# First stage of a graph and mixer layer kernel: x asked for in parts of 1, 2, 4 and then 7 blocks, weights asked for first, table work placed between the first blocks

## What was changed

x is loaded in 9 parts of 1, 2, 4 and six times 7 blocks. ACT issues the six weight loads first, on three semaphores of two loads each, and the nine other loads in threes at the end of turns 0, 1 and 2. SP issues part 0 of x first, then the loads of the ends, parts 1 and 2, the six copies of the edge lists (which ACT issued before) and part 3. On DVE the counting stands behind `normal(0)`, the step tables in turn 2, the copy of the turned table in turn 5; on PE the sum of the counts stands behind the projection of block 0, the turning of the table behind that of block 3. `spreads(g)` of the parts of 7 stands at the turn 5 blocks ahead of the part's first (3 for part 3), `invert(g)` two turns later, and `root(g)` between them, now behind XT and ahead of the five copies. POOL's first three additions stand between its gathers.

```diff
-    PARTS = 7
-    each = NB // PARTS
+    sizes = [1, 2, 4] + [7] * (NB // 7 - 1)
+    PARTS = len(sizes)
+    begin = [sum(sizes[:g]) for g in range(PARTS + 1)]
+    part = [g for g in range(PARTS) for _ in range(sizes[g])]
+    ahead = [max(3, begin[g] - 5) if g > 2 else g - 1 for g in range(PARTS)]
...
         @block.sync
+            rows(0)
             sp.wait_ge(end_set, 1)
...
-            rows(0)
-            sp.wait_ge(wp_in, 16 * 6)
             rows(1)
+            rows(2)
+            sp.dma_start(m.dst_rows[0:FULL, :], a.dst[0:cut].rearrange("(t p) -> t p", p=P)).then_inc(e_in, 16)
+            sp.dma_start(m.src_rows[0:FULL, :], a.src[0:cut].rearrange("(t p) -> t p", p=P)).then_inc(e_in, 16)
...
+            rows(3)
...
-                if s % 4 == 1 and s // 4 + 2 < PARTS:
-                    rows(s // 4 + 2)
+                if s % 4 == 1 and s // 4 + 4 < PARTS:
+                    rows(s // 4 + 4)
...
         @block.gpsimd
             for r in range(SROWS):
...
-            pool.wait_ge(w_in, 16 * 9)
-            for b in range(NB):
...
+                if r == 1:
+                    pool.wait_ge(w_in, 16 * 9)
+                if 1 <= r <= 3:
+                    base(r - 1)
+            for b in range(3, NB):
+                base(b)
...
         @block.scalar
-            act.dma_start(m.dst_rows[0:FULL, :], a.dst[0:cut].rearrange("(t p) -> t p", p=P)).then_inc(e_in, 16)
-            act.dma_start(m.src_rows[0:FULL, :], a.src[0:cut].rearrange("(t p) -> t p", p=P)).then_inc(e_in, 16)
...
-                act.dma_start(out, src, allow_slow_non_contiguous=True).then_inc(wp_in, 16)
+                act.dma_start(out, src, allow_slow_non_contiguous=True).then_inc(wp_in[n // 2], 16)
...
+            def roots_at(s):
+                for g in range(1, PARTS):
+                    if s == ahead[g] + (g > 2):
+                        root(g)
...
                     nc.scalar.activation(XT[:, u, :, :], PX[:, u, 0:D].rearrange("p (k t) -> p k t", k=2), ACT.Copy).then_inc(xt_made, 1)
+                roots_at(s)
...
-                if s % 5 == 2 and s // 5 + 1 < PARTS:
-                    root(s // 5 + 1)
+                for k in range(3 * s, 3 * s + 3):
+                    if k < 9:
+                        load_behind(k)
...
         @block.tensor
-            pe.wait_ge(counted, 1)
             pe.wait_ge(made, 12)
-            nc.tensor.matmul(PX[:, 0, 0:NB], m.ones[:, :], CUT, start=True, stop=True).then_inc(counted, 1)
-            pe.wait_ge(tab_known, 1)
-            nc.tensor.transpose(PX[0:TABS * SROWS, 1, 0:P], TABF.rearrange("p k r -> p (k r)"), m.ident[:, :]).then_inc(tab_turned, 1)
+            def early(b):
+                if b == 0:
+                    pe.wait_ge(counted, 1)
+                    nc.tensor.matmul(PX[:, 0, D:D + NB], m.ones[:, :], CUT, start=True, stop=True).then_inc(counted, 1)
+                if b == 3:
+                    pe.wait_ge(tab_known, 1)
...
-                    if b == 0:
-                        pe.wait_ge(tiles_known, 1)
-                    if b == 1:
+                    if b == 2:
+                        pe.wait_ge(counted, 3)
+                    if b == 5:
                         pe.wait_ge(tab_made, 1)
...
                     ins.then_inc(done, 1)
+                    early(b)
...
         @block.vector
                 if real(s):
                     normal(s)
-                if s % 5 == 1 and s // 5 + 1 < PARTS:
-                    spreads(s // 5 + 1)
-                if s % 5 == 3 and s // 5 + 1 < PARTS:
-                    invert(s // 5 + 1)
+                if s == 2:
+                    step_tables()
+                for g in range(1, PARTS):
+                    if s == ahead[g]:
+                        spreads(g)
+                    if s == ahead[g] + 2 * (g > 2):
+                        invert(g)
+                if s == 0:
+                    rows_before()
+                if s == 5:
+                    tables_out()
```

More of the change, by code:

```diff
@@ L213, in _ @@
                              allow_slow_non_contiguous=True).then_inc(end_in, 16)
[L214 to L222, removed]
-            rows(0)
-            sp.wait_ge(wp_in, 16 * 6)
-            rows(1)
+            rows(1)
+            rows(2)
+            cut = FULL * P
+            one = lambda v: v.rearrange("(o p) -> o p", o=1)
+            sp.dma_start(m.dst_rows[0:FULL, :], a.dst[0:cut].rearrange("(t p) -> t p", p=P)).then_inc(e_in, 16)
+            sp.dma_start(m.src_rows[0:FULL, :], a.src[0:cut].rearrange("(t p) -> t p", p=P)).then_inc(e_in, 16)
+            sp.dma_start(one(m.dst_rows[FULL, 0:ELAST]), one(a.dst[cut:E])).then_inc(e_in, 16)
+            sp.dma_start(one(m.src_rows[FULL, 0:ELAST]), one(a.src[cut:E])).then_inc(e_in, 16)
+            sp.wait_ge(pad_made, 2)
+            sp.dma_start(one(m.dst_rows[FULL, ELAST:P]), PADI[0:1, 0:P - ELAST]).then_inc(e_in, 16)
+            sp.dma_start(one(m.src_rows[FULL, ELAST:P]), PADI[1:2, 0:P - ELAST]).then_inc(e_in, 16)
+            rows(3)
             def tables(s):
@@ L323, in _, with base @@
             pool.wait_ge(tiles_known, 1)
+            def base(b):
+                pool.wait_ge(x_in[part[b]], 32 if part[b] == PARTS - 1 else 16)
+                if b >= 3:
+                    pool.wait_ge(xb_out[b % 3], b // 3 * 16)
+                nc.gpsimd.tensor_tensor(XB[:, b % 3, :], X[:, b, :], m.rows[:, 1, :], ALU.add).then_inc(xb_made, 1)
             for r in range(SROWS):
@@ L328, in _ @@
                         in_offset=bass.IndirectOffsetOnAxis(ap=TI[:, r:r + 1], axis=0)).then_inc(rows_in, 16)
-            pool.wait_ge(w_in, 16 * 9)
-            for b in range(NB):
[L332 to L336, removed]
+                if r == 1:
[4 more added lines that the diff above has]
+                base(b)
         @block.scalar
         def _(act):
-            cut = FULL * P
-            one = lambda v: v.rearrange("(o p) -> o p", o=1)
-            act.dma_start(m.dst_rows[0:FULL, :], a.dst[0:cut].rearrange("(t p) -> t p", p=P)).then_inc(e_in, 16)
-            act.dma_start(m.src_rows[0:FULL, :], a.src[0:cut].rearrange("(t p) -> t p", p=P)).then_inc(e_in, 16)
[L345 to L350, removed]
             full = lambda v: v.rearrange("(o c) -> o c", o=1).broadcast_to([P, D])
             mix = a.L0_mix_Wqkv.rearrange("(k p) n -> p k n", p=P)
-            for out, src in (
+            for n, (out, src) in enumerate((
                 (m.WP[:, :, 0:256], a.L0_gnn_Wq.rearrange("(k p) n -> p k n", p=P)),
@@ L360, in _ @@
                 (m.WP[:, :, 1280:1536], mix[:, :, 0:D]),
-            ):
-                act.dma_start(out, src, allow_slow_non_contiguous=True).then_inc(wp_in, 16)
-            for out, src in (
+            )):
+                act.dma_start(out, src, allow_slow_non_contiguous=True).then_inc(wp_in[n // 2], 16)
+            behind = (
                 (m.Wo[:, :, :], a.L0_gnn_Wo.rearrange("(k p) n -> p k n", p=P)),
@@ L370, in _, with load_behind @@
                 (m.b1c[:, :], a.L0_ffn_b1.rearrange("(k p) -> p k", p=P)),
-            ):
+            )
+            def load_behind(k):
+                out, src = behind[k]
                 act.dma_start(out, src, allow_slow_non_contiguous=True).then_inc(w_in, 16)
@@ L485, in _ @@
[L485 to L499, removed]
@@ L521, in spreads @@
                 dve.wait_ge(x_in[g], 32 if g == PARTS - 1 else 16)
-                for b in range(g * each, (g + 1) * each):
+                for b in range(begin[g], begin[g + 1]):
                     t.inc(nc.vector.bn_stats(BNST[:, b, :], X[:, b, :]))
                 t.wait()
-                for b in range(g * each, (g + 1) * each):
+                for b in range(begin[g], begin[g + 1]):
                     nc.vector.bn_aggr(m.stat[:, b, :], BNST[:, b, :]).then_inc(stat_var, 1)
```

99 lines of the change are left out of this document (65 added, 34 removed).

## The program it belongs to

```python
xn = _layernorm(x, axis=-1)
q = (h @ Wq); k = (h @ Wk); v = (h @ Wv)          # graph attention, h = xn
qkv = x @ Wqkv                                    # linear attention, x = xn
q = jax.nn.softmax(q, axis=-1) * SCALE            # per head of 32
k = jax.nn.softmax(k, axis=2)                     # over all rows: its column maxima are gathered here
```

## Where the time went without the edit

| | |
|---|---|
| median of 3 executions | 1975.08 us (1963.52 to 1978.16) |
| the profiled execution | 1981.36 us |
| its span in the trace | 1979.6 us |
| granted clock of PE over the span, mean | 0.946 |
| first stage | about 0 to 318 us of the span |
| second stage (edges) | about 318 to 1770 us |
| PE busy over the span | 1727.2 us (87%) |
| DVE, ACT, POOL busy | 1384.0, 1081.8, 1007.0 us |

### Profiler output for the unedited kernel

How to read it: one execution, slowest core, us unless ns; L and a number is a source line. 1 busy time by engine, 2 the same in 40 slices (tenths; PEclk the granted TensorE clock), 3 DMA queues, 4 the chain that set the end, 5 groups by cost and what they waited for, 6 DMA issues and landing times. The chain is left out here.

```text
span 1979.6 us, 34964 instructions
## 1 busy us (share of the span) xinstructions
PE 1727.2 (87%) x6870; PEld 1086.3 (55%) x6871; DVE 1384.0 (70%) x2695; ACT 1081.8 (55%) x2752; POOL 1007.0 (51%) x1091
## 2 busy tenths in 40 slices
PE   5998996789999899999999999999989799259997
PEld 2444443455555555555555555555554588155765
DVE  4756444888888888888888888888885499740111
ACT  2344333566666666666666666666664499302221
POOL 3111114776666666777667776667660244003432
PEclk9999997899999999999999999999996799659999
DMA  6554547888888888888888888888770388301110
GB/s 200 185 194 155 193 172 222 238 247 242 232 230 229 230 233 241 227 230 232 230 239 232 229 230 231 239 230 228 227 228 6 91 251 247 107 6 58 53 51 30
DMA packets 215237, 374.80 MB, mean 189 GB/s; under 512 B 33729, under 2 KB 139434, under 8 KB 215130
## 3 DMA queue, kind: packets, MB, share of 16 engines
q0 software_dynamic: 70592, 232.24, 40.8%
q1 hardware_dynamic: 140358, 138.18, 22.2%
q10 hardware_dynamic: 4212, 3.56, 0.7%
HBM read 311.05 MB, written 63.62 MB: 189 GB/s over the span
## 5 line engine op out<-in xcount | busy, mean ns | idle before, releaser
L823 POOL DMA_INDIRECT arena<-kv_rows,source x832 | 816.8, 982 | 356.2 <-issue 223.5
L967 PE MATMUL PACC<-arena 128*128 (+1 forms) x1664 | 596.0, 441 | 11.7 <-DVE PACC L1166 3.8
L953 PE MATMUL PQ<-block_rows,arena 128*128 x1664 | 515.4, 400 | 62.8 <-DVE arena L1092 58.8
L874 ACT ACTIVATE block_rows<-PACC x832 | 319.3, 384 | 372.4 <-PE PACC L973 306.1
L953 PEld LDWEIGHTS PQ<-block_rows,arena 128*128 128x128 f32 x1664 | 301.4, 193 | 121.8 <-issue 79.7
L967 PEld LDWEIGHTS PACC<-arena 128*128 128x128 f32 x1664 | 259.3, 193 | 56.8 <-issue 46.2
L1092 DVE TENSOR_TENSOR arena<-PQ,arena 128x1024 f32<-128x1024 f32 x208 | 253.9, 1221 | 37.5 <-DMA arena<-kv_rows,source 22.9
L1106 DVE TENSOR_TENSOR arena<-arena,PSM 128x1056 f32<-128x1056 f32 x208 | 259.1, 1246 | 27.8 <-PE PSM L1025 27.8
L449 PE MATMUL PP<-w_project,arena 128*128 128x512 f32 x588 | 265.9, 603 | 0.1
L1098 DVE TENSOR_REDUCE w_project<-arena 128x32 f32<-128x1024 f32 x208 | 251.9, 1212 | 0.0
L973 PEld LDWEIGHTS PACC<-arena 1*128 1x128 bf16 x832 | 75.6, 91 | 295.9 <-issue 295.9
(11 more groups left out here) (288 smaller groups left out, 1992.9 us busy)
## 6 DMA issues: line engine op xcount, KB each, us to landing
arena<-rel_rows SPq DMA_DIRECT2D x104, 256.0 KB
arena<-kv_rows,source POOLq DMA_INDIRECT x832, 3.9
kv_rows<-arena SPq DMA_DIRECT2D x49, 260.0 KB, 2.0
xn_rows<-arena SPq DMA_DIRECT2D x98, 128.0 KB, 2.2
w_project<-chunk_tables SPq DMA_DIRECT2D x52, 132.0 KB
mix_v_rows<-arena SPq DMA_DIRECT2D x49, 128.0 KB, 2.0
mix_k_rows<-arena SPq DMA_DIRECT2D x49, 128.0 KB, 1.9
xb_rows<-arena SPq DMA_DIRECT2D x49, 128.0 KB, 1.9
```

The costliest lines, as they stand in the source:

```text
L823: nc.gpsimd.indirect_dma_start(out=RING[:, u * GROUP + j, :], out_offset=None, in_=m.kv_d[:, :], in_offset=bass.IndirectOffsetOnAxis(ap=m. ...
L874: nc.scalar.activation(m.QA[:, ds(w // 4, AW)], PA[:, ds(bank(w % 4), AW)], ACT.Copy).then_inc(shut, 1)
L953: ins = nc.tensor.matmul(PQ[:, q % 2, j * D:(j + 1) * D], OHT[:, q // 2, 4 * (q % 2) + j, :], m.QA[:, ds(start, D)], start=True, stop=True)
L967: nc.tensor.matmul(PA[:, ds(bank(v % 4), AW)], OH[:, q // 2, 4 * (q % 2) + j, :], m.arena[:, ds(place + (4 * q + j) * KVW + D, AW)], start ...
```

## Expected

PE was taken to pace the first stage, losing time to the 23 us before its first projection and 14.9 us of later waits. Gains of 8.3 and 12.2 make 20.5 off 1975.08: 1954.6 us, range 1943 to 1967.

## Measured

| | before | after |
|---|---|---|
| median of 16 runs (lowest to highest), us | 1977.17 (1963.52 to 1982.80) | 1954.50 (1944.72 to 1965.45) |
| profiled execution, us (its span) | 1981.36 (1979.6) | 1965.45 (1963.7) |
| first projection starts | 22.96 | 14.59 |
| T(5) starts | 46.90 | 40.66 |
| last projection of the stage ends | 310.24 | 293.93 |

What follows compares the result with a forecast made beforehand.

Steps and rivals of the forecast that it cites:

- Part 1: Start of the stage: first projection at 12.3 us instead of 22.96, 10.7 us earlier; bounds 11.8 and 17.3.
- Part 2: Table work among the first blocks: PE loses 0.75, 1.65, 0.2 and 0.75 us, so 8.3 of 10.7 us remain at T(5).
- Part 3, the root: Later turns with an inversion: root ahead of the copies is done in time, removing holes of some 2 us.
- holes of the exponential's load: Turns with a root behind T(5): the exponential's table load costs 0.5 us each, five of them, 2.3 us.
- Part 3, collisions: Statistics of parts 4 and 6 meet other DVE work: holes of 1.95 us before T(10) and before T(24).
- the 1.0 set aside for the clock: Loop behind T(5): 1.0 us for one chance in two that each hole of 1.95 lowers TensorE's clock.
- Part 3, gathers: DVE's wait for POOL's last gather, issued at 44 to 45 and landing 4 to 6 later: 0.3 us lost.
- the 1.5 for signals and clock: Loop behind T(5): 0.5 us for signals and 1.0 for a lowered clock, added to the holes.
- Bound by the loads: Start: x1 and ends land 8.4 us after issue, first projection at 17.3; gain 15.5, time 1959.6; chance 0.15.
- The holes stay: Loop: waits move to the exponential or collisions, 2 us a part as before; 1962 to 1965 us; chance 0.15.
- Slower, at the low level: T(1) to T(6): TensorE stays at its lower clock, projections double; five such blocks give 1981.2 us; chance 0.03.
- A switch costs twice: Five turns with a root: exponential late by another 1.28, holes 1.8 instead of 0.5; 1961.0 us; chance 0.05.

Runs made afterwards that it cites:

- e3: Changed kernel with part 1 of x asked for ahead of the seven loads of ends; 1942.78 us, stage ends at 290.53.
- e1: Changed kernel with the roots of the 7-block parts put back behind the five copies; 1978.83 us, stage ends at 313.75.
- e2: Kernel before with only the loop's new order (statistics five blocks ahead, root ahead of the copies), start untouched; 1964.53 us, stage ends at 297.54.
- e5: Changed kernel with one unused single-column exponential behind each root of the 7-block parts; 1958.37 us, stage ends at 290.07.
- e4: Changed kernel with statistics of parts 4 and 6 in turns 6 and 22 instead of 9 and 23; 1957.31 us, stage ends at 289.22.
- e7: Changed kernel with the marks, the last 1.6 us of table work, moved from turn 2 to turn 5; 1963.03 us, stage ends at 292.11.
- e6: Changed kernel with the counting of ends in turn 1 instead of turn 0; 1963.24 us, stage ends at 293.65.

## Afterwards

### Why the prediction was right, point by point

The time fell, and by the size forecast; two terms of the sum were about 2 us too good. That the medians agree within 0.1 us is luck: the stage gave 4.2 us less than the sum, and the spread behind the stage is larger than that. The sum gave 8.3 + 12.2 = 20.5; the stage shows 46.90 - 40.66 = 6.2 and 263.34 - 253.27 = 10.1, 16.3 in all. Whether the 3 us between that and the ratio's 19.4 are anything but spread, the interval (15.2 to 23.5) cannot say.

- **Part 1.** The mis-sized term is x1's landing: 8.3 taken, 10.65 found, 6.0 behind its issue. I had put it near the small transfer of the earlier trace rows; it came nearer to the earlier trace rows. The 3.28 us of issuing the ends I had counted; a flight of 6.0 instead of 3.4 I had not. In e3, where x1 is asked for ahead of the ends, it lands 4.0 after its issue. Start: 14.59 for 12.3. T(0) at 6.73 was better than 7.7.
- **Part 2.** Right in size: 26.07 us from the first projection to T(5) for 26.35. Holes of 0.30, 1.49, 0.33 and 0.37 for 0.75, 1.65, 0.2 and 0.75. In part this is luck: block 0 took 6.54, near the short end of 6.50 to 7.88.
- **Part 3, the root.** Right, and shown by e1 and e2. The five holes of the exponential's load sum to 3.4 (0.60 to 0.64, and 0.90 before T(12)) for 2.3; e5 shows that they are that load.
- **Part 3, collisions.** 1.53 and 1.75 for 1.95 each, at the turns named; e4 shows them to be the statistics. None was followed by a slow projection, so the 1.0 set aside for the clock was not needed. (The forecast read the 2.15 of before as a wait that lowers it; before has a second one of 2.15, at 197.45, that did not, see below.)
- **Part 3, gathers.** 1.14 for 0.3. DVE's timeline shows the wait (L604 begins `rows_known`), with the last gather issued at 45.71 in POOL's:

```profile
50.26 0.41 DVE L570 TENSOR_SCALAR arena<-arena,stat,rstd 128x256 f32<-128x256 f32 x1
52.29 0.63 DVE L604 CAST arena<-arena 128x896 f32<-128x896 int32 x1 [1.62 <-DMA arena<-src_rows,arena]
```

  It lands 6.6 us after its issue, past the 4 to 6 taken, and it is issued later because the start is. The landing varies: 3.9 in e7, 4.2 in e1, 5.3 in e6, 6.7 in e5.
- **What was missing: a hole costs more than its idle time.** The 5.37 of a block contain an overlap. Without a hole the next transpose starts 5.15 after the projection's start (58.47, then 63.62), 0.17 before the projection's end. With the 0.63 before T(33) it starts 201.82 - 195.87 = 5.95 after, 0.80 late, and that block then takes 207.25 - 201.82 = 5.43, another 0.06. Some 0.23 more for each of eight holes is 1.8 us. Idle 7.8, edges 1.5, these 1.8 and 45 x 5.37 make 252.8 of the 253.27 found. Against the 251.2 forecast, the holes are 1.3 more and this is 1.8 more; the 1.5 for signals and clock was not needed, and 0.5 is left open. The ends of matmuls in the profile are modelled, so only the starts in this reckoning are measured.

The rivals. (1) *Bound by the loads*: half so; 14.59 lies between 12.3 and 17.3, and one line's place in a queue decides it (e3). (2) *The holes stay*: no, 14.2 became 7.8; e1 shows what that looks like. (3) *Slower, at the low level*: no, the projections of blocks 1 to 6 took 5.32. (4) *A switch costs twice*: no; the exponential follows its load by 0.01 (78.25 + 1.28, then 79.54), and its holes are near 0.6, not 1.8. The Trainium skill, page "ScalarE: Activation LUTs", section "What ACT_TABLE_LOAD costs", counts a drain of about 1.38 behind each load; no row here shows it, so the measurement decides.

### What to carry to other kernels

Where an engine waits for a result in every turn, put short work with a table switch into that wait: with the turns of the statistics that go with it, that was worth 12.7 us here (e2), and the new kernel without it ends its stage later than before (e1). The switch back can go there too, for another 3.3 in the loop (e5). A load that the start hangs on belongs ahead of the many small ones in its queue. A gain at the start is kept only as far as the work moved out of it finds room in later turns: 6.0 us at T(5) became 3.6 at the end of the stage (after against e2).

### What the runs showed of the hardware that was not expected

**After an idle time of two microseconds TensorE's clock is lower in some cases only.** Waits of PE of 2 us or more behind the first projection stand in before, e1 and e6 alone. Those of 2.06 to 2.33 us came eight times: three were followed by a projection of 7.01 (after 2.15, 2.15 and 2.25), five by one of 5.32 (2.06, 2.15, 2.15, 2.24, 2.33). All four of 2.81 to 3.70 were followed by 6.24 to 7.99, none below 2. Two waits of before have the same length and not the same end: that of 2.15 before 134.97 in the earlier trace rows, and this one:

```profile
197.45 0.44 PE L431 MATMUL PX<-ident,arena 128*128 128x128 f32 x2 [2.15 <-DVE arena L538]
197.72 5.32 PE L449 MATMUL PP<-w_project,arena 128*128 128x512 f32 x12
```

The granted clock of PE is 0.76 from 134.97 to 142.10 and 1.00 from 197.45 to 202.88. What decides between them these rows do not show.

**The granted clock does not show the level of the first block.** PE's weight loads in after:

```profile
15.44 0.34 PEld L474 LDWEIGHTS PP<-w_project,arena 128*128 128x128 f32 x1 [0.52 <-issue]
16.29 0.34 PEld L474 LDWEIGHTS PP<-w_project,arena 128*128 128x128 f32 x1 [0.52 <-issue]
17.10 0.19 PEld L474 LDWEIGHTS PP<-w_project,arena 128*128 128x128 f32 x1 [0.47 <-issue]
17.53 0.19 PEld L474 LDWEIGHTS PP<-w_project,arena 128*128 128x128 f32 x1 [0.24 <-issue]
```

They go from one in 0.85 us to one in 0.43, the two levels' ratio, at about 17 us, while the windows view gives a granted clock of 1.00 throughout. In e4, with the same start, the last long one stands at 18.81. The moment at which the spacing falls makes block 0 vary between 6.50 and 7.88, and that can hide an edit of 1 us at the start, as in e6.

**The same work behind the stage takes 19 us more or less.** The windows of after and of e3 from the end of the stage on (busy time with instructions of PE, PEld, DVE, ACT and POOL, granted clock, DMA share, GB/s):

```profile
293.93:1963.70 1669.77, 1454.55 (x6168) 963.56 (x6167) 1217.46 (x2176) 963.62 (x2396) 949.54 (x1011) 0.94 0.66 190
```

```profile
290.53:1941.00 1650.47, 1435.94 (x6167) 956.93 (x6167) 1217.21 (x2176) 962.97 (x2396) 951.12 (x1011) 0.95 0.66 193
```

e3 took 19 us less there, at a granted clock of 0.95 instead of 0.94, as much as the whole change brings; the other eight traces lie between 1663.2 and 1669.4. What makes the difference is not shown. A single time of this kernel says little about an edit of a few microseconds; the end of its stage says more.
